# One gathered tile in 15 replaced by columns that ScalarE and VectorE copy, VectorE two at a time

### Which function is being tuned?

```python
h = max(layernorm(x), 0)
# twice (W1.., W2..), with leaky_relu behind each:
msg = h[src] @ W_msg + edge_attr_32 @ W_edge
agg = segment_max(msg, dst);  agg[-inf] = 0
c   = leaky_relu(agg + h @ W_root + b)
x = x + c2;  h = max(layernorm(x), 0)
# once:
w   = relu(edge_attr_17 @ W1.T + b1) @ W2.T + b2
agg = segment_sum(w * h[src], dst)
x = x + relu(h @ Ws.T + bs + agg @ Wn.T + bn)
```

### What does the change do?

Of each 15 tiles GpSimd gathers 14. For the last tile (the fifth of the third batch) the features of the source nodes come out of `feat_all`, which holds the transposed features of all nodes in the SBUF, a node per column. SyncE loads the 128 node numbers into one row; ScalarE and VectorE load them into registers, at most 32 at a time, and copy each lane's column into `col_rows`, which has two sides. TensorE multiplies these by W_msg on top of the attribute term (k = 0, 1) or transposes them (k = 2). ScalarE has 96, 92 and 72 lanes in the three stages, in three sections, and VectorE the other 32, 36 and 56. VectorE's instruction takes two columns `one` and `two` as scalars and writes `(first_only & one) ^ two` into two columns, with `first_only` all ones in the first and zero in the second; a last xor over the pairs separates the first from the second.

```diff
+MAX_REGS = 32
+ACT_COLS = [[(0, 32), (32, 64), (64, 96)], [(0, 32), (32, 64), (64, 92)], [(0, 24), (24, 48), (48, 72)]]
+DVE_COLS = [(96, 128), (92, 128), (72, 128)]
...
+POOL_TILES = [SB - (r == COL_R) for r in range(RING)]
...
+        def act_columns(side, begin, end):
+
+            for lane, col in zip(range(begin, end), load_columns(mybir.EngineType.Activation, begin, end)):
+                last = nc.scalar.copy(col_rows[:, side, lane:lane + 1], feat_all[0:D, bass.ds(col, 1)])
+            return last
+
+        def dve_columns(side, begin, end):
+
+            bits, feats = col_rows.bitcast(I32), feat_all.bitcast(I32)
+            for first in range(begin, end, MAX_REGS):
+                stop = min(first + MAX_REGS, end)
+                cols = load_columns(mybir.EngineType.DVE, first, stop)
+                for lane in range(first, stop, 2):
+                    one, two = (feats[0:D, bass.ds(col, 1)] for col in cols[lane - first:lane - first + 2])
+                    last = nc.vector.tensor_scalar(bits[:, side, lane:lane + 2], first_only[0:D, :], one, two,
+                                                   ALU.bitwise_and, ALU.bitwise_xor)
+            return last
...
-                        for c in range(SB):
+                        for c in range(POOL_TILES[r]):
                             pool.indirect_dma_start(
...
+                        if r == COL_R:
+
+                            pe.wait_ge(act_copied[k], (i + 1) * RING)
+                            pe.wait_ge(dve_copied[k], i + 1)
+                            last = nc.tensor.matmul(term[r][:, COL_C * D:COL_C * D + D], col_rows[:, side, :],
+                                                    MSG_W[k][:, :], start=False, stop=True)
...
+                        act.wait_ge(act_idx_loaded[r], (k * ITERS + i + 1) * 16)
+                        if not early:
+
+                            act.wait_ge(term_ready[k], (i - 2) * RING + COL_R + 1)
+                        act.sem_inc(act_turn, 1)
+                        act_columns(side, *ACT_COLS[k][r]).then_inc(act_copied[k], 1)
...
+                        if r == 0:
+
+                            dve.wait_ge(dve_idx_loaded, (k * ITERS + i + 1) * 16)
+                            if not early:
+
+                                dve.wait_ge(term_ready[k], (i - 2) * RING + COL_R + 1)
+                            dve.sem_inc(dve_turn, 1)
+                            dve_columns(side, *DVE_COLS[k]).then_inc(dve_paired, 1)
+                            dve.wait_ge(dve_paired, k * ITERS + i + 1)
+                            begin, end = DVE_COLS[k]
+                            pairs = col_rows.bitcast(I32)[:, side, begin:end].rearrange("d (n two) -> d n two", two=2)
+                            v.tensor_tensor(pairs[:, :, 0], pairs[:, :, 0], pairs[:, :, 1], ALU.bitwise_xor
+                                            ).then_inc(dve_copied[k], 1)
```

More of the change, by code:

```diff
@@ L65 @@
 FAR = float(1 << 20)
-assert NT % (NB * NRING) == 0 and NITERS > 3 and ITERS > 3
+assert NT % (NB * NRING) == 0 and NITERS > 3 and ITERS == HEAD + 2 * PAIRS + TAIL and HEAD % 2 == 1
 def gnn_program(nc, x, src, dst, ea32, ea17, w1_msg, w1_root, w1_edge, w2_msg, w2_root, w2_edge,
@@ L202, in gnn_program @@
         LAYERS = range(3)
-        src_loaded = [[sem(f"src_loaded_{k}_{r}") for r in range(RING)] for k in LAYERS]
-        attr_loaded = [[sem(f"attr_loaded_{k}_{r}") for r in range(RING)] for k in LAYERS]
+        src_loaded = [sem(f"src_loaded_{r}") for r in range(RING)]
+        attr_loaded = [sem(f"attr_loaded_{r}") for r in range(RING)]
         gathered = [[sem(f"gathered_{k}_{r}") for r in range(RING)] for k in LAYERS]
-        dumped = [[sem(f"dumped_{k}_{r}") for r in range(RING)] for k in LAYERS]
+        dumped = [sem(f"dumped_{r}") for r in range(RING)]
         gather_turn = sem("gather_turn")
-        keep_copied = [sem(f"keep_copied_{k}") for k in LAYERS]
         term_ready = [sem(f"term_ready_{k}") for k in LAYERS]
@@ L212, in gnn_program @@
         scanned = [sem(f"batch_scanned_{k}") for k in LAYERS]
+        act_idx_loaded = [sem(f"scalar_indices_loaded_{r}") for r in range(RING)]
+        dve_paired = sem("vector_pairs_ready")
+        dve_idx_loaded = sem("vector_indices_loaded")
+        cols_kept = sem("turned_columns_kept")
+        act_turn, dve_turn, idx_turn = sem("scalar_turn"), sem("vector_turn"), sem("index_turn")
+        act_copied = [sem(f"columns_copied_by_scalar_{k}") for k in LAYERS]
+        dve_copied = [sem(f"columns_copied_by_vector_{k}") for k in LAYERS]
         state_init = [sem(f"state_init_{k}") for k in LAYERS]
@@ L243, in gnn_program @@
         root_kept = sem("root_terms_kept")
-        feat_stored = {k: [sem(f"features_stored_{k}_{q}") for q in range(NRING)] for k in (0, 1, 2)}
-        prev_loaded = {k: [sem(f"features_loaded_{k}_{q}") for q in range(NRING)] for k in (1, 2, 3)}
+        s_feat_ones = sem("feature_ones_rows_ready")
         store_ready = [sem(f"store_rows_ready_{k}") for k in PHASES]
@@ L264, in edge_loop, with sided_loop @@
                 body(i, False)
+        def sided_loop(eng, body):
+            for i in range(HEAD):
+                body(i, i % 2, i == 0, i < 2, False)
+            with eng.Fori(0, PAIRS) as j:
+                body(j * 2 + HEAD, 1, False, False, False)
+                body(j * 2 + (HEAD + 1), 0, False, False, False)
+            for i in range(ITERS - TAIL, ITERS):
+                body(i, i % 2, False, False, i == ITERS - 1)
         def node_loop(eng, body):
@@ L269, in node_loop, with skewed_steps @@
                 body(i, False)
+        def skewed_steps(iters, ring, lead, follow, start=None):
+            steps = iters * ring
+            lead(0, 0, True)
+            for b in range(steps):
+                i, r = divmod(b, ring)
+                if start:
+                    start(i, r, i == 0)
+                if b + 1 < steps:
+                    lead((b + 1) // ring, (b + 1) % ring, b + 1 < ring)
+                follow(i, r, i == 0)
         def skewed_loop(eng, iters, ring, lead, follow, ahead=1, start=None):
@@ L292, in skewed_loop, with node_tile, load_columns @@
                 body(i, False, iters - i)
-        def node_batch_t(i, q):
-            return bass.ds((i * NRING + q) * (NB * P), NB * P)
+        feat_cols = feat_all[:, :].rearrange("d (p t) -> d t p", t=NT)
+        def node_tile(rows, i, q, c, n=1):
+            return feat_cols[0:rows, bass.ds((i * NRING + q) * NB + c, n), :]
+        def load_columns(kind, begin, end):
+            _, cols = nc.values_load_multi_w_load_instructions(
+                idx_row[0:1, begin:end], engines=[kind], min_val=0, max_val=N - 1,
+                skip_runtime_bounds_check_because="src holds node numbers")
+            return cols
+        def act_columns(side, begin, end):
[12 more added lines that the diff above has]
+            return last
         def node_cols(i, q):
@@ L314, in loads @@
                                  ).then_inc(rowidx_loaded[k][q], 16)
[L315 to L319, removed]
                 def stores(i, q, first):
@@ L356, in node_phase @@
                     sp.wait_ge(s_noderow_w, 16)
[L357 to L361, removed]
                 skewed_loop(sp, NITERS, NRING, loads, stores, ahead=NRING + 1)
             def load_src(k, b, r):
-                sp.dma_start(src_ring[:, r, :], src[:, bass.ds(b * SB, SB)]).then_inc(src_loaded[k][r], 16)
+                sp.dma_start(src_ring[:, r, :], src[:, bass.ds(b * SB, SB)]).then_inc(src_loaded[r], 16)
             def load_attr(k, b, r):
@@ L369, in load_attr, with load_idx @@
                 sp.dma_start(attr_ring[0:width, r, :], attr[:, bass.ds(b * (SB * P), SB * P)]
-                             ).then_inc(attr_loaded[k][r], 16)
+                             ).then_inc(attr_loaded[r], 16)
+            def load_idx(i, begin, end, loaded):
+                lanes = src[begin:end, bass.ds(i * (RING * SB) + (COL_R * SB + COL_C), 1)]
+                with nc.allow_non_contiguous_dma("one index of each lane"):
+                    sp.dma_start(idx_row[0:1, begin:end], lanes.rearrange("p o -> o p")).then_inc(loaded, 16)
             def first_loads(k):
@@ L378, in first_loads @@
                     if k > 0:
-                        sp.wait_ge(gathered[k - 1][r], 16 * SB * ITERS)
+                        sp.wait_ge(gathered[k - 1][r], 16 * POOL_TILES[r] * ITERS)
                     load_src(k, r, r)
                     load_attr(k, r, r)
+                if k > 0:
+                    sp.wait_ge(act_copied[k - 1], RING * ITERS)
+                    sp.wait_ge(dve_copied[k - 1], ITERS)
+                for r in range(RING):
+                    load_idx(0, *ACT_COLS[k][r], act_idx_loaded[r])
+                load_idx(0, *DVE_COLS[k], dve_idx_loaded)
             def edge_phase(k):
@@ L575, in edge_phase, with layer01 @@
```

(52 more changed lines are left out.)

96 lines of the change are left out of this document (54 added, 42 removed).

### What does the profiler show before the change?

How to read it: one execution, slowest core, us unless ns; L and a number is a source line. 1 busy time by engine, 2 the same in 40 slices (tenths; PEclk the granted TensorE clock), 3 DMA queues, 4 the chain that set the end, 5 groups by cost and what they waited for, 6 DMA issues and landing times.

```text
span 12679.8 us, 138413 instructions
## 1 busy us (share of the span) xinstructions
PE 7050.6 (56%) x26735; PEld 5559.1 (44%) x26735; DVE 5478.1 (43%) x13727; ACT 1286.7 (10%) x4110; POOL 9474.2 (75%) x9984
## 2 busy tenths in 40 slices
PE   5545455454545533333333333347777777777777
PEld 4444444444444533333333333335555555555555
DVE  6555555555555333333333333343333333333332
ACT  1000000000000000000000000011111111111111
POOL 5777777777777677777777777767777777777777
PEclk5555555555555555555555555555555555555555
DMA  3333333333333333333333333333333333333333
GB/s 116 92 92 92 92 92 92 92 92 92 91 92 92 107 92 92 92 92 92 92 92 92 92 92 92 92 106 87 86 87 86 86 87 86 87 87 86 86 87 93
DMA packets 980877, 1162.54 MB, mean 92 GB/s; under 512 B 504974, under 2 KB 752752, under 8 KB 980602
## 3 DMA queue, kind: packets, MB, share of 16 engines
q0 software_dynamic: 319200, 490.93, 20.0%
q1 hardware_dynamic: 661546, 671.36, 15.8%
q10 hardware_dynamic: 112, 0.04, 0.0%
HBM read 651.86 MB, written 509.46 MB: 92 GB/s over the span
## 4 chain that ended last, share of the span: by engine, by line
POOL 43%; issue 35%; DMA 11%; DVE 10%; POOLq 1%; PE 0%; SPq 0%; DVEq 0%; ACT 0%; ACTq 0%
POOL rows_ring L441 41%; DMA rows_ring<-table,src_ring 10%; DVE state_ring L971 7%; DVE rows_ring L956 3%; POOL agg L476 2%; POOLq L263 0%; PE bank L531 0%; PE bank L506 0%; SPq L345 0%; DVEq L955 0%; DMA agg<-running,row_ring 0%; DMA fix_vals<-running,fix_row 0%; POOLq L439 0%; DMA running<-fix_vals,fix_row 0%; DVE act_t L850 0%
## 5 line engine op out<-in xcount | busy, mean ns | idle before, releaser
L441 POOL DMA_INDIRECT rows_ring<-table,src_ring x9675 | 9172.6, 948 | 3066.5 <-issue 2785.6
L586 PE MATMUL bank<-w_edge_sb,attr_ring 32*128 32x96 f32 x12900 | 3150.5, 427 | 2459.1 <-DMA attr_ring<-in_ea 2458.1
L956 DVE TENSOR_TENSOR rows_ring<-bank,rows_ring 128x480 f32<-128x480 f32 x1935 | 1272.8, 658 | 6392.4 <-DMA rows_ring<-table,src_ring 6392.4
L586 PEld LDWEIGHTS bank<-w_edge_sb,attr_ring 32*128 32x128 f32 x12900 | 2842.9, 324 | 2701.9 <-issue 2611.1
L971 DVE SCALAR_TENSOR_TENSOR state_ring<-state_ring,keep_ring,rows_ring 128x96 f32<-128x96 f32 x9675 | 3114.3, 322 | 445.3 <-DVE rows_ring L956 126.6
L604 PE MATMUL bank<-attr_ring,w_h_sb 18*96 18x512 f32 x1290 | 1297.4, 1107 | 928.8 <-DMA attr_ring<-in_ea 926.6
L594 PE MATMUL bank<-lo_hot,hi_hot 128*98 128x128 bf16 x3225 | 496.2, 318 | 2019.9 <-DVE hi_hot L950 2019.9
L617 PE MATMUL bank<-w_e_sb,hid_ring 97*128 97x96 f32 x6450 | 1579.1, 432 | 0.0
L617 PEld LDWEIGHTS bank<-w_e_sb,hid_ring 97*128 97x128 f32 x6450 | 1423.6, 328 | 178.8 <-issue 178.8
L594 PEld LDWEIGHTS bank<-lo_hot,hi_hot 128*98 128x98 bf16 x3225 | 360.1, 194 | 2175.5 <-DVE hi_hot L950 2175.5
L749 ACT ACTIVATE keep_ring<-keep_mul,far_below 128x5 f32 (+1 forms) x1290 | 385.5, 299 | 7624.8 <-DVE state_ring L971 7618.2
(11 more groups left out here) (100 smaller groups left out, 986.7 us busy)
## 6 DMA issues: line engine op xcount, KB each, us to landing
running<-state_ring SPq DMA_DIRECT2D x1935, 240.0 KB, 2.0
rows_ring<-table,src_ring POOLq DMA_INDIRECT x9675, 2.5
attr_ring<-in_ea SPq DMA_DIRECT2D x1290, 80.0 KB, 2.2
src_ring<-in_src SPq DMA_DIRECT2D x1935, 2.5 KB, 1.7
attr_ring<-in_ea SPq DMA_DIRECT2D x645, 45.0 KB
feat_dram<-feat_t SPq DMA_DIRECT2D x42, 336.0 KB, 3.4
prev_t<-feat_dram SPq DMA_DIRECT2D x42, 336.0 KB, 3.6
table<-store SPq DMA_DIRECT2D x28, 336.0 KB, 2.8
```

The costliest lines, as they stand in the source:

```text
L441: pool.indirect_dma_start(rows_ring[:, r, c, :], None, table[k][:, :], bass.IndirectOffsetOnAxis(ap=src_ring[:, r, c:c + 1], axis=0),).the ...
L586: last = nc.tensor.matmul(term[r][:, c * D:c * D + D], attr_ring[0:DE0, r, c * P:c * P + P], w[:, :], start=True, stop=True)
L956: v.tensor_tensor(flat(rows_ring[:, r]), term[r][:, 0:BD], flat(rows_ring[:, r]), join).then_inc(combined[k], 1)
```

### How long did it take before?

| | |
|---|---|
| time, median of 3 runs | 12684.46 us (12681.44 to 12684.64) |
| profiled execution, its own time | 12681.61 us |
| its span | 12679.8 us |
| GpSimd busy | 9474.2 us (75%) |
| TensorE busy, matmul | 7050.6 us (56%) |
| VectorE busy | 5478.1 us (43%) |
| ScalarE busy | 1286.7 us (10%) |
| mean DMA rate | 92 GB/s |
| chain that ended last | GpSimd 43%, issue 35%, DMA 11%, VectorE 10% |

### What was predicted before the run?

GpSimd's gathers were taken to bound the edge stages; 815 us less gave 11,870 us, with some 10 us more at most from features skipping DRAM. Some gain lost where an engine does not fit made it 11,950 us, range 11,840 to 13,100.

### What happened to the run time?

Slower: a run takes 0.82% more time than it did.

The kernel after takes 12784.77 us in the median of four runs (12784.1 to 12797.22) against 12684.45 us before: a ratio of 1.0082 over all runs, with a 95% interval of 1.0065 to 1.0099, so about 100 us slower. The profiled execution has a span of 12795.7 us.

The account below looks back on a forecast made before the run.

Parts of the forecast that it names:

- The gathers bind the edge stages: Three edge stages: GpSimd's gathers set the time; 645 fewer at 1.264 us save 815 us if nothing else exceeds 17.7 us.
- ScalarE's copies at 80 to 100 ns from start to start: ScalarE, per iteration: 96 one-column copies take 8 to 10 us, leaving 8 to 10 us for register loads and addresses.
- 32 lanes must fit into the other 7 us, which have semaphore gaps in them: VectorE, first window: busy 10.5 us per iteration, so its 32 lanes must fit in the other 7 us.
- the engines about fit: All engines beside the gathers: added work about fits, some gain lost where one does not, giving 11,950 us.
- which its 72 lanes allow for: ScalarE, third window: its own work is 3.4 us per iteration, which its 72 lanes there leave room for.
- The strongest way to the other side: ScalarE: register loads at say 130 ns a lane, 96 lanes about 21 us, end near 13,400 us; slower: chance 0.33.
- some of the gain lost: Edge stages: where an engine does not fit, part of the gain goes, so 11,950 us in place of 11,870 us.

### Why was the prediction wrong?

The main cause: the change moves work onto VectorE, which in the first stage had about 6 us to spare in each iteration of 15 tiles, and what it gets is more than that. Loading 32 column numbers into registers takes it 2.6 us, 16 two-column instructions 3.3 us; the first stage has one such block per iteration, the last one has 56 lanes and a block of 9.2 us. On top, the scan's mask is now read at an address worked out from the loop's counter, and five scan steps take 2.17 us in place of 1.73. VectorE then sets the pace in the first edge stage. In the third, VectorE's block and TensorE's products wait for each other in turn, and that round trip sets the pace. The gathers wait for both: 18.93, 17.54 and 20.38 us per iteration against 18.80, 18.78 and 18.77 before. With VectorE's register loads alone left out the kernel took 11873.6 us, and with its whole block left out 11872.8; with the mask of the scan at a fixed address it took 12415.5; with ScalarE's copies left out it took 12776.3, as good as the 12784.8 with all of them.

The terms of the prediction, one by one:

- The gathers bind the edge stages, and one in 15 less is worth 815 us as long as nothing else needs more than 17.7 us. Right: without VectorE's block the kernel is 814 us faster than before, at 17.51 to 17.56 us per iteration, and the second stage of the kernel as changed runs at 17.54. (The 1.264 us per gather and the 10.5 us of VectorE come from a window that takes in part of a node stage; inside the first edge stage they are 1.253 and 10.8.)
- ScalarE's copies at 80 to 100 ns from start to start, with some 90 ns a lane left for loads and addresses. Right: 32 copies take 3.06 us, 96 ns each, and 96 lanes fit; that engine never set the time. The Trainium skill, "VectorE: DVE Perf Modes", in its section on the TRN2 errata, says that SBUF-source instructions on both engines pay a fixed cost each, so that many small ones pay it many times. This trace agrees in kind: a copy of one column lasts 187 ns. But the next one starts 96 ns behind it, so about half of that cost is hidden here.
- "32 lanes must fit into the other 7 us, which have semaphore gaps in them", and then that "the engines about fit". This is the step that failed. The block for 32 lanes takes 6.2 us, and the three scans 1.3 us more than before (3 x 0.44), which makes 7.5 us. The 7 us were what the busy times left; open were, by VectorE's waits for gathered rows before (7.1 us of 18.8), only 5.8 us at the gathers' new pace of 17.5. The sum is over by 1.7 us, and the stage came out 1.4 us longer than the gathers need. The prediction set no price against the 7 us and did not see the slower scan, though the diff shows the mask's new address. With either part taken back it fits or nearly so: without the register loads the stage took 17.53 us, and with the mask's address fixed 17.66 us, the kernel then 12415.5 us. The Trainium skill, "Runtime: NRT & Kernel Launch", section "Instruction fetch mechanics", gives about 200 ns per register for loads from HBM. Here the loads come from the SBUF and 32 of them leave a gap of 2.6 us, 81 ns each, and no run here shows one from HBM.
- The third stage was checked for ScalarE alone ("which its 72 lanes allow for"). The same check for VectorE was left out, and so was the order of the waits: TensorE waits for the copied columns before it goes on to the next batch, and VectorE then waits 2.1 us for that batch's products. TensorE's part of this round trip takes 8.1 us, VectorE's join and scan 3.2 and its block of 56 lanes 9.2, together the 20.4 to 20.6 us of the iteration. With the register loads left out, the block 3.4 us shorter, the stage ran at the gathers' 17.52. With the mask at a fixed address VectorE's own work was 16.9 us, and the stage still took 19.9. Two other orders of TensorE's products made the kernel slower, 13696.7 and 12875.3 us, so no run shows an order without this wait. This stage alone costs 215 x 1.61 = 346 us.
- The strongest way to the other side named ScalarE's register loads. The mechanism, loads that cost as much as the copies, was right in kind; the engine was the wrong one. ScalarE was busy for 1.2 of 19 us before, and VectorE for 10.5.

The median of the result, 12784.8 us, lies within the stated range, but on the other side of the time before than the forecast 11,950 us. The range reached that far for the sake of ScalarE, so that it holds the measured time is luck. What the forecast called "some of the gain lost" was the whole gain and 100 us more: +28, -267 and +346 us in the three stages.

### What carries over to other kernels?

When work is moved off a bottleneck, add up for each engine that takes it, stage by stage, all that its queue does in one period, with the register loads and the address arithmetic that the busy times leave out: VectorE was busy for 73% of the first stage in the records and had no time left. Then look for two engines that wait for each other around the new work, because such a round trip can be longer than either engine's own sum: 19.9 us against 16.9 in the third stage with the mask at a fixed address. The engine to mistrust is the one that already works in line with the bottleneck (here VectorE, whose late scan holds back the next gather) and not the idlest one. An instruction that takes two elements at once gains only if it costs less than two of the others: here 207 ns for two columns on VectorE stood against 2 x 96 ns on ScalarE.

### What was not expected of the hardware?

TensorE's granted clock was 1.00 (2.4 GHz) throughout after the change, and 0.50 (1.2 GHz) in all three edge stages before. Before, it fell from 1.00 in the first 20 us to 0.50 by 60 us, in the first node stage, with TensorE busy 29.6 of the 40 us between, and did not rise again. After, TensorE was busy 36.6 us of the same 40 and the clock did not fall. The lengths of the products in the records did not change: the 32x96 product of the edge attributes has a mean of 427 ns at both. Nor did the clock decide the time of the kernel before: one of the executions of it that were timed beside the edits had a granted clock of 0.998 and took 12691.8 us, against 12685.7 to 12691.9 us at 0.50. What set the clock is not shown here.

A mask column read at an address from the loop's counter, in place of a fixed one, lengthened a chain of five scan steps from 1.74 to 2.17 us, 0.09 us a step, on an engine whose steps wait for each other. Whatever the address costs did not hide behind the step before; whether it is the arithmetic or the reading of the address is not shown.
